# Latent causal attention: steps of one query tile with the exponentials as stationary operand, and the diagonal masked by GpSimd

**Profiler page.** How to read it: one execution, slowest core, us unless ns; L and a number is a source line. 1 busy time by engine, 2 the same in 40 slices (tenths; PEclk the granted TensorE clock), 3 DMA queues, 4 the chain that set the end, 5 groups by cost and what they waited for, 6 DMA issues and landing times.

```text
span 1548.1 us, 29679 instructions; the slowest of 8 cores (1506.6 to 1548.1 us)
## 1 busy us (share of the span) xinstructions
PE 1368.6 (88%) x11214; PEld 755.7 (49%) x11214; DVE 557.2 (36%) x1060; ACT 552.0 (36%) x727; POOL 341.0 (22%) x403
## 2 busy tenths in 40 slices
PE   3999878899998888999998669989989959996997
PEld 1545423444443233333332346767757736774775
DVE  4720476861135767556436621111111101110110
ACT  1842532221135667788888211111111101110111
POOL 3330100356101020110110123222323212331321
PEclk9999999999999899999999779999999989998998
DMA  9999999999999999999999983742653792378246
GB/s 196 214 117 107 125 108 107 174 201 109 130 157 109 107 137 136 154 139 145 133 149 146 276 268 63 209 103 53 165 157 62 207 304 49 63 244 273 48 104 191
DMA packets 66438, 229.76 MB, mean 148 GB/s; under 512 B 12992, under 2 KB 14016, under 8 KB 63872
## 3 DMA queue, kind: packets, MB, share of 16 engines
q0 software_dynamic: 54352, 174.65, 70.4%
q1 hardware_dynamic: 11664, 44.83, 9.7%
q10 hardware_dynamic: 288, 8.39, 1.7%
HBM read 520.39 MB, written 109.31 MB: 407 GB/s over the span
## 4 chain that ended last, share of the span: by engine, by line
PE 71%; DMA 10%; DVE 8%; issue 5%; ACT 4%; POOL 0%; DVEq 0%; another core or an unknown queue 0%; POOLq 0%; ACTq 0%; SPq 0%
PE PO L679 16%; PE PSQ L661 14%; PE PO L492 7%; PE PSQ L317 7%; DMA accT<-wb,N 6%; PE PSQ L469 5%; PE PSQ L426 4%; PE PSQ L405 3%; PE PO L510 3%; DMA N<-wb,N 2%; PE PSQ L430 2%; PE PSQ L373 2%; PE PSQ L422 2%; PE PSQ L434 2%; ACT N L1284 2%
## 5 line engine op out<-in xcount | busy, mean ns | idle before, releaser
L1284 ACT ACTIVATE N<-PSQ 128x1024 bf16<-128x1024 f32 (+1 forms) x320 | 270.1, 897 | 87.8 <-PE PSQ L469 47.3
L1334 ACT ACTIVATE N<-PSQ 128x512 bf16<-128x512 f32 x156 | 93.1, 598 | 523.5 <-PE PSQ L661 523.5
L492 PE MATMUL PO<-N,accT 128*128 128x512 bf16 (+3 forms) x640 | 175.1, 356 | 0.9 <-DVE stg L1023 0.6
L679 PE MATMUL PO<-accT,N 128*128 128x512 bf16 x672 | 155.9, 392 | 22.0 <-DMA accT<-wb,N 22.0
L661 PE MATMUL PSQ<-A,accT 128*128 128x128 bf16 x2688 | 156.5, 221 | 7.1 <-DMA accT<-wb,N 6.2
L1183 DVE TENSOR_SCALAR N<-PO,N 128x512 f32<-128x512 f32 x78 | 55.0, 746 | 297.3 <-PE PO L679 291.0
L661 PEld LDWEIGHTS PSQ<-A,accT 128*128 128x128 bf16 x2688 | 154.6, 99 | 12.5 <-issue 8.3
L1603 POOL DMA_INDIRECT out<-N x39 | 62.7, 1609 | 379.0 <-DVE N L1183 339.4
L679 PE MATMUL PO<-N 128*128 128x512 bf16 x576 | 131.4, 388 | 11.4 <-DMA N<-wb,N 11.4
L469 PE MATMUL PSQ<-N 64*128 64x512 bf16 (+3 forms) x640 | 116.2, 356 | 25.1 <-ACT N L1284 22.0
L661 PE MATMUL PSQ<-A,N 128*128 128x128 bf16 x2304 | 133.4, 220 | 4.8 <-DMA N<-wb,N 4.2
(11 more groups left out here) (272 smaller groups left out, 1683.4 us busy)
## 6 DMA issues: line engine op xcount, KB each, us to landing
wb<-w POOLq DMA_DIRECT2D x16, 4096.0 KB, 101.1
accT<-x SPq DMA_DIRECT2D x16, 512.0 KB, 11.1
out<-accT SPq DMA_DIRECT2D x16, 512.0 KB, 18.8
A<-out SPq DMA_DIRECT2D x16, 512.0 KB, 13.4
out<-A SPq DMA_DIRECT2D x12, 512.0 KB, 19.8
accT<-wb ACTq DMA_DIRECT2D x1, 4096.0 KB, 17.0
N<-wb ACTq DMA_DIRECT2D x1, 4096.0 KB, 31.5
accT<-wb SPq DMA_DIRECT2D x2, 2048.0 KB, 25.6
```

What stands on the lines that cost most here:

```text
L492: ins = pe.matmul(out=PO[pi % 2][:, o * 512 + off:(o + 1) * 512], lhsT=accB[:, kc * 1536 + p * 192 + o * 64:kc * 1536 + p * 192 + o * 64 + ...
L679: ins = pe.matmul(out=SB[half], lhsT=hidT[i % 2][:, kh * 128:(kh + 1) * 128], rhs=W2R[s][:, kh * D + half * 512:kh * D + (half + 1) * 512] ...
L1284: a.activation(out=PT[n % NP].rearrange("p (o n) -> p o n", o=2)[:, :, off:512], in_=PSQ[:, (n % 2) * 1024:(n % 2) * 1024 + 1024].rearrang ...
L1334: a.activation(out=hidT[i % 2][:, n * 512:(n + 1) * 512], in_=QB[n], func=AF.Silu).then_inc(sm["a_silu"], 1)
```

**Timings so far.**

| what | value |
|---|---|
| median of 3 runs | 1537.35 us (1532.43 to 1538.02) |
| span of the profiled execution (core 3) | 1548.1 us |
| spans of the other cores | 1506.6 to 1536.1 us |
| TensorE busy over the span | 1368.6 us, 88% |
| ScalarE busy | 552.0 us, 36% |
| VectorE busy | 557.2 us, 36% |
| GpSimd busy | 341.0 us, 22% |
| expert weight casts (wb<-w) | 16 transfers of 4096 KB, issued from 48.1 to 676.8 us, median 101.1 us to landing |
| share of the 16 DMA engines busy | 1.00 to 1.03 from 800 to 840 us, 0.71 from 840 to 850 us |

**Computes.**

```python
x = x + linear_attention(layernorm(x), Wq, Wk, Wv, Wo)
h = layernorm(x)
q = (rms(h, g1) @ fWq); c = rms(h, g1) @ Wdkv; k = c @ Wuk; v = c @ Wuv      # 16 heads of 64
a = softmax(where(causal, q @ k.T / 8, -1e9))
h2 = h + (a @ v) @ fWo
z = rms(h2, g2)
top2 = top_k(z @ gate_w, 2); gates = softmax(top2)
x = x + h2 + sum(gates[e] * (silu(z @ w1[e]) @ w2[e]) for e in top2)
```

**Patch.** A step is now four units of one query tile; a unit is a pair of heads and one key tile, so there are 272 steps and all exponentials are 1024 wide. The scores of a unit are two matmuls of 128 columns. The product with V has the 128x128 exponentials as the stationary operand and 66 columns moving (64 of V and two of ones), so the outputs have the queries on the partitions; VectorE divides by the sum when it takes six or four heads out. The four mask matmuls of a diagonal step are gone: GpSimd sets the exponentials of a diagonal unit to zero with an affine select, in place. The attention output is transposed on TensorE (item t) instead of the fin items. The items of a tile are cut into parts and put between the steps by a plan, 1.42 parts a step, so that only the last tile's are left behind the last step. The product with V trails by one step more than before.

```diff
-    NSTEP = steps_before(4, 0)
-    STEPS = [(g, p, kc) for g in range(4) for p in range(8) for kc in range(4 * g + 4)]
+    TSTEP = [t * (t + 1) for t in range(NT + 1)]
+    STEPS = [(t, i) for t in range(NT) for i in range(2 * (t + 1))]
+    NSTEP = len(STEPS)
+    def units(n):
+        t, i = STEPS[n]
+        return [((4 * i + x) // (t + 1), (4 * i + x) % (t + 1)) for x in range(4)]
+    def diagonal(n):
+        return [x for x, (p, kc) in enumerate(units(n)) if kc == STEPS[n][0]]
+    def cut_before(n):
+        return sum(len(diagonal(i)) for i in range(n))
...
+    GROUPS = [list(range(0, 4)), list(range(4, 8)), list(range(8, 12)), [12, 13], [14, 15]]
+    GROUP_OF = {t: g for g, ts in enumerate(GROUPS) for t in ts}
+    PARTS = {"t": 2, "y": 8, "zt": 2, "lg": 1, "rank": 1, "tab": 2, "tl": 3, "yl": 6}
+    RATE = 1.42
...
         def scores(n):
-            g, p, kc = STEPS[n]
-            off = max(0, kc - 4 * g) * 128
-            if n >= 2:
-                pe.wait_ge(sm["a_exp"], n - 1)
+            t = STEPS[n][0]
             bank = [PSQ[:, (n % 2) * 1024 + o * 512:(n % 2) * 1024 + (o + 1) * 512] for o in range(2)]
-            for o in range(2):
-                ins = pe.matmul(out=bank[o][:, off:512], lhsT=N1v[64 * o:64 * o + 64, p, kc * 128:(kc + 1) * 128],
-                                rhs=N2q[64 * o:64 * o + 64, p, g * 512 + off:(g + 1) * 512], start=True,
-                                stop=(kc < 4 * g))
-            if kc >= 4 * g:
-                pe.matmul(out=bank[0][:, off:off + 128], lhsT=idnX[0:64, :], rhs=negX[0:64, :], start=False, stop=False)
-                pe.matmul(out=bank[1][:, off:off + 128], lhsT=idn[64:128, :], rhs=neg[64:128, :], start=False, stop=False)
-                pe.matmul(out=bank[0][:, off:off + 64], lhsT=idn[0:64, :], rhs=neg[0:64, 0:64], start=False, stop=True)
-                ins = pe.matmul(out=bank[1][:, off:off + 64], lhsT=idnX[64:128, :], rhs=negX[64:128, 0:64],
-                                start=False, stop=True)
+            us = units(n)
+            for x, (p, kc) in enumerate(us):
+                c = slice(x * 128, (x + 1) * 128)
+                for o in range(2):
+                    ins = pe.matmul(out=bank[o][:, c], lhsT=N1v[64 * o:64 * o + 64, p, kc * 128:(kc + 1) * 128],
+                                    rhs=N2q[64 * o:64 * o + 64, p, t * 128:(t + 1) * 128], start=(x == 0),
+                                    stop=(x == 3))
             ins.then_inc(sm["t_sc"], 1)
         def weighted(n):
-            g, p, kc = STEPS[n]
-            pi = 8 * g + p
-            off = max(0, kc - 4 * g) * 128
-            pe.wait_ge(sm["a_exp"], n + 1)
-            if kc == 0 and pi >= 2:
-                pe.wait_ge(sm["v_on"], pi - 1)
-            if kc == 0 and n > 0 and window(*STEPS[n - 1][:2]):
-                pe.wait_ge(sm["v_ti"], TIDX[window(*STEPS[n - 1][:2])[-1]] + 1)
-            for o in range(2):
-                ins = pe.matmul(out=PO[pi % 2][:, o * 512 + off:(o + 1) * 512],
-                                lhsT=accB[:, kc * 1536 + p * 192 + o * 64:kc * 1536 + p * 192 + o * 64 + 128],
-                                rhs=PT[n % NP][:, o * 512 + off:(o + 1) * 512],
-                                start=(kc == 0), stop=(kc == 4 * g + 3))
+            t = STEPS[n][0]
+            if cut_before(n + 1) > cut_before(n):
+                pe.wait_ge(sm["g_tri"], cut_before(n + 1))
+            for x, (p, kc) in enumerate(units(n)):
+                b = 3 * t + p // 3
+                if kc == 0 and p % 3 == 0 and b >= 2:
+                    pe.wait_ge(sm["v_on"], b - 1)
+                for o in range(2):
+                    at = (2 * (p % 3) + o) * VW
+                    ins = pe.matmul(out=slot_of(b)[:, at:at + VW],
+                                    lhsT=PT[n % NP][:, o * 512 + x * 128:o * 512 + (x + 1) * 128],
+                                    rhs=vOn[:, kc, 2 * p + o, :],
+                                    start=(kc == 0 and p % 3 == 0 and o == 0),
+                                    stop=(kc == t and p in (2, 5, 7) and o == 1))
             ins.then_inc(sm["t_av"], 1)
...
-        for n, (g, p, kc) in enumerate(STEPS):
+        for n in range(NSTEP):
+            pe.wait_ge(sm["a_exp"], n + 1)
             if n + 2 < NSTEP:
-                pe.wait_ge(sm["a_exp"], n + 1)
                 scores(n + 2)
-            weighted(n)
-            if window(g, p) and kc == 3:
-                pe.wait_ge(sm["v_on"], 8 * g + p)
-            for it in items_at(g, p, kc):
-                tail_item(it, PO[(p + 1) % 2][:, (TIDX[it] % 2) * 512:(TIDX[it] % 2) * 512 + 512])
+            if n > 0:
+                weighted(n - 1)
+            for it, part in PLAN.get(n - 1, []):
+                tail_part(it, part)
+        weighted(NSTEP - 1)
+        for it, part in PLAN.get(NSTEP - 1, []):
+            tail_part(it, part)
...
+        def heads_out(t, b):
+            n, nh = 3 * t + b, heads(b)
+            o = slot_of(n)[:, 0:nh * VW].rearrange("p (h c) -> p h c", c=VW)
+            r = rcD[:, 6 * (n % 2):6 * (n % 2) + nh].rearrange("p (h c) -> p h c", c=1)
+            v.wait_ge(sm["t_av"], end_step(t, b) + 1)
+            v.reciprocal(out=r, in_=o[:, :, 64:65]).then_inc(sm["v_rd"], 1)
+            if b == 0 and t >= NO:
+                v.wait_ge(sm["t_ti"], TIDX[("t", t - NO, 0)] + 1)
+            if n == 0:
+                v.wait_ge(sm["t_pj"], len(PJ))
+            v.wait_ge(sm["v_rd"], n + 1)
+            b0, b1 = broadcast_tensor_aps(o[:, :, 0:64], r)
+            v.tensor_tensor(out=OB[t % NO][:, b * 384:b * 384 + nh * 64].rearrange("p (h c) -> p h c", c=64),
+                            in0=b0, in1=b1, op=ALU.mult).then_inc(sm["v_on"], 1)
...
-        for n, (g, p, kc) in enumerate(STEPS):
-            off = max(0, kc - 4 * g) * 128
-            a.wait_ge(sm["t_sc"], n + 1)
+        for n in range(NSTEP):
             if n >= NP:
                 a.wait_ge(sm["t_av"], n - NP + 1)
-            a.activation(out=PT[n % NP].rearrange("p (o n) -> p o n", o=2)[:, :, off:512],
-                         in_=PSQ[:, (n % 2) * 1024:(n % 2) * 1024 + 1024].rearrange("p (o n) -> p o n", o=2)[:, :, off:512],
+            a.wait_ge(sm["t_sc"], n + 1)
+            a.activation(out=PT[n % NP], in_=PSQ[:, (n % 2) * 1024:(n % 2) * 1024 + 1024],
                          func=AF.Exp, scale=0.125).then_inc(sm["a_exp"], 1)
-            if (g > 0 and g < 3 and p == 7 and kc == 3) or (g, p, kc) == (3, 6, 10):
-                gate_exp(g - 1)
-            if g > 1 and 1 <= p <= 4 and kc == 4 * g + 3:
-                square_sum(4 * (g - 1) + p - 1)
-            if g == 1 and 2 <= p <= 5 and kc == 1:
-                square_sum(p - 2)
+            if n in GATE_AT:
+                gate_exp(GATE_AT[n])
+            if n in SQUARE_AT:
+                square_sum(SQUARE_AT[n])
...
-        CASTS = {(0, 2): 9, (0, 6): 10, (1, 1): 11, (1, 6): 12, (2, 2): 13, (2, 6): 14, (3, 1): 15}
-        for qg in range(4):
-            for p in range(8):
-                if (qg, p) in CASTS:
-                    cast_weights(CASTS[(qg, p)])
-                if qg > 0 and 1 <= p <= 4:
...
+        CASTS = {8: 9, 30: 10, 64: 11, 104: 12, 148: 13, 196: 14, 240: 15}
+        RESIDUAL_AT = {min(ENDED[("y", t, 1)] + 5, NSTEP - 1): t for t in range(NT - 1)}
+        for n in range(NSTEP):
+            if n in CASTS:
+                g.wait_ge(sm["t_av"], n)
+                cast_weights(CASTS[n])
+            for x in diagonal(n):
+                g.wait_ge(sm["a_exp"], n + 1)
+                w = PT[n % NP].rearrange("p (o n) -> p o n", o=2)[:, :, x * 128:(x + 1) * 128]
+                g.affine_select(out=w, in_=w, pattern=[[0, 2], [1, 128]], compare_op=ALU.is_ge, fill=0.0, base=0,
+                                channel_multiplier=-1).then_inc(sm["g_tri"], 1)
+            if n in RESIDUAL_AT:
+                residual(RESIDUAL_AT[n])
+        residual(NT - 1)
```

More of the change, by code:

```diff
@@ L251, in build @@
[L251 to L254, removed]
-    TIDX = {it: i for i, it in enumerate(TI)}
[L257 to L275, removed]
@@ new lines, in end_step, with heads, tail_order @@
+    def end_step(t, b):
+        return TSTEP[t] + ((3, 6, 8)[b] * (t + 1) - 1) // 4
+    def heads(b):
+        return 6 if b < 2 else 4
+    GROUPS = [list(range(0, 4)), list(range(4, 8)), list(range(8, 12)), [12, 13], [14, 15]]
+    GROUP_OF = {t: g for g, ts in enumerate(GROUPS) for t in ts}
+    PARTS = {"t": 2, "y": 8, "zt": 2, "lg": 1, "rank": 1, "tab": 2, "tl": 3, "yl": 6}
+    def tail_order():
+        w = []
+        extra = {}
+        for g in range(3):
+            t = GROUPS[g][-1] + 2
+            extra[(t, 0)] = [("rank", g, 0)]
+            for k, at in enumerate(((t, 1), (t + 1, 0), (t + 1, 1), (t + 2, 0))):
+                extra[at] = extra.get(at, []) + [("tab", g, k)]
+        for t in range(NT - 1):
+            w.append(("t", t, 0))
+            w.append(("y", t, 0))
+            if t > 0:
```

(206 more changed lines are left out.)

458 lines of the change are left out of this document (131 added, 327 removed).

**Outcome.** Change in run time: +0.83%.

The changed kernel took 1555.1 us (median of 6 runs) against 1537.68 us for the kernel before (6 runs). The ratio is 1.0083, with a 95% interval of 1.0045 to 1.012: it is slower by 0.8%. The ratio leaves out two disturbed executions of 1590.39 and 1633.67 us, which the median includes. The profile shows core 2, whose span is 1552.6 us; the spans of the other cores are 1502.2 to 1544.0 us.

What follows compares the result with a forecast made beforehand. The prediction took ScalarE's exponentials to bound the attention stage. From 1537 us it took 74 for that stage and 20 for the stretch behind it, and added 17 at the experts: 1460 us, range 1430 to 1500.

Steps and rivals of the forecast that it cites:

- TensorE has to stay below one exponential per step: Attention stage: TensorE's products with V, scores and items need 0.8 to 1.1 us a step, close to ScalarE's pace.
- the 295 forecast: Attention stage: expected at 295 us after the change, 74 less than before.
- ScalarE at 0.935 us per exponential, 273 us of work: Attention stage: 272 full exponentials at 0.935 us make 254 us, plus about 19 us for 15 square sums.
- The reading that ScalarE's idle time before the change lay at diagonal steps and group edges: Attention stage before: ScalarE busy 282 of 369 us, the rest going to diagonal steps and group edges.
- GpSimd's selects are mostly hidden: Diagonal units: 128 selects of twice the width take about 55 us of GpSimd, mostly hidden behind the extra step.
- The stretch behind the last step loses 20 us: Stretch behind the attention stage, 62 us: loses the work of three of the last four tiles, about 20 us.
- 17 us given back because casts and first expert loads overlap the start of the experts: Start of the experts: casts fill the DMA engines until 845 us and overlap it with first expert weights, costing 17 us.
- The way to a slower kernel, weight loads of 0.095 us that do not overlap: Attention stage: unoverlapped weight loads before small matmuls make a step 1.8 us, the kernel about 1645 us; slower given 0.07.

**Why the prediction was wrong.**

The prediction said 1460 us, by an attention stage of 295 us at the pace of ScalarE. The main cause of the miss, and of the slower kernel, is that TensorE ran out of instructions. The change replaces 4 matmuls a full step by 16 short ones, so that the stage issues 4984 matmuls and as many weight loads where there were 2230 of each, and a block of instructions (16.4 KB) is used up in some 8 us, where it lasted 16.7 us before. While the casts of the expert weights fill the DMA engines, blocks arrive late: TensorE stood still 24 times for 1 to 6 us, 58 us in all on core 2, with no wait that the profile shows, and every one of these pauses ended 0.9 to 1.5 us after a block had landed. With the casts moved behind the stage and nothing else changed, the stage took 348.5 us instead of 398.4: 50 us. (The whole kernel then took 1768.0 us, as the experts wait for their weights.) In the kernel before, splitting its matmuls to 128 columns, with the old mask and the old roles, raised the stage from 367.7 to 446.8 us and the kernel by 5.0%; with the casts moved away as well, the stage came back to 380.0 us.

The points one by one:

- **"TensorE has to stay below one exponential per step", and 0.8 to 1.1 us a step suffice.** This is the step that failed. The array time was sized rightly: in a stretch without pauses the scores take 0.33 us, the products with V 0.26 us and the items 0.3 to 0.5 us, 0.90 to 1.11 us a step. But only the array was asked, and not the supply of instructions, although the rows before showed both halves of it: 2230 matmuls in the stage, and DMA engines busy all the time. The profile has no name for the cause; it stands there as "issue", in the middle of groups of matmuls that wait for nothing. Of the 103 us between the 295 forecast and the 398.4 measured, moving the casts took away 50 and cutting the residual add to one column another 27; 26 are left.
- **The granted clock got no term in the sum; it was taken to stay as it was, 0.98.** It was 0.87 in the stage. After a pause of 2.75 us the granted clock stood at 0.50, the lower level of 1.2 GHz, and groups of eight score matmuls took 0.61 us, where they take 0.40 us at 2.4 GHz. The clock followed the pauses: with the casts away and the residual add cut to one column it was 0.97 behind the first 46 us. So the 60 us of pauses without a releaser are not the whole bill.
- **ScalarE at 0.935 us per exponential, 273 us of work.** Nearly right as a floor: in both kernels ScalarE is busy 281 to 282 us in the stage. The stage with the casts moved and without the residual add took 321 us, 26 over the 295 forecast. In that run ScalarE still waited 41 us for scores; it was idle for 15 of the first 46 us, beside the last casts. How the rest divides among VectorE's smaller delays and steps that take TensorE 1.11 us, longer than an exponential, no run separates. The reading that ScalarE's idle time before the change lay at diagonal steps and group edges was only partly right: of 86 us, 38 stood ahead of diagonal steps and 14 ahead of the first full step of a pair of heads, but 33 ahead of other full steps.
- **GpSimd's selects are mostly hidden.** Right: the 128 selects take 0.42 us each, TensorE waits 6.4 us for them in all, and leaving the mask out saved 6 us, no more than the cores differ by. But GpSimd cost something else. Its residual add of 1024 float32 columns (2.35 us, in the kernel before as well) holds some instructions of VectorE, such as one of 0.30 us that then takes 2.48 us, and the new order puts the copy that the projection needs behind it. That is worth 27 us (348.5 to 321.2) with the casts away and about 7 us (398.4 to 391.6) with them. The Trainium skill, SBUF — State Buffer, "SBUF: two separate sides", describes a port pair that GpSimd and certain VectorE instructions take exclusively for a whole instruction. The trace agrees, with 2.48 us beside 2.35 us.
- **The stretch behind the last step loses 20 us.** Nearly: 61.0 to 46.7 us, 14.3 less. Of the four last tiles one is left, but the routing tables stay.
- **17 us given back because casts and first expert loads overlap the start of the experts.** It did not occur: the stage ended later than before and not earlier, the experts' stage is 1.9 us shorter, and TensorE waits 28 us for their weights in it instead of 44. The conflict with the casts had been seen, but on the wrong victim: the data of the experts and not the instructions of TensorE.
- **The way to a slower kernel, weight loads of 0.095 us that do not overlap.** Not seen: eight products with V take 0.26 us from their start to that of the next group, with their eight weight loads. That the kernel came out slower, to which 0.07 was given, had another cause.

The sum of what was measured: -5.4 + 30.7 - 14.3 - 1.9 = +9 us by the medians of the cores, against the +13 us that the ratio of 1.0083 gives for the slowest core.

**What to carry to other kernels.**

Before cutting matmuls into shorter ones, count TensorE's instructions per microsecond beside its columns, and look at what the DMA engines carry at that time: here one block per 16.7 us beside saturated DMA engines went unnoticed, and one per 8 us did not. A pause that the profile puts down to issue, in the middle of a run of matmuls without waits, points to a late block of instructions; an instruction packet that lands about a microsecond before the pause ends shows it. A stage with many short instructions gains from being kept clear of bulk transfers, but they have to go somewhere: here, moved behind the stage, they cost the experts far more (1741 to 1814 us for the kernel) than the 50 to 67 us that the stage gained. A placement with few and long instructions beside the transfers, and without that price, was not tried.

**What the runs showed of the hardware.**

- TensorE's instruction stream goes through the same DMA engines as the data. With those full of the float32 to bf16 casts for most of the stage, a block of 16.4 KB came every 9.6 to 9.9 us on average in three kernels with short matmuls (the changed kernel, the kernel before with its matmuls split, and the changed one with the residual add cut to one column), and TensorE had 18 to 24 pauses over 1 us put down to issue on the profiled core. With the casts moved, the engines 22 to 27% busy over the stage and the same streams, a block came every 7.9 to 8.5 us, and the two or three such pauses left all began before 510 us, while casts still ran. The experts' stage of the changed kernel, with one block per 11.8 us (53 in 623 us) and a DMA share of 0.55, has no wait of TensorE that is put down to issue.
- The Trainium skill, Runtime: NRT & Kernel Launch, Instruction fetch mechanics, says that the sequencer streams its instructions in blocks of 16 KiB through its own DMA queue and that the cost of crossing a boundary is "mostly hidden". The block size agrees with the trace (0.67 MB in 41 packets). The cost does not agree: some 60 us of pauses in one stage of 407 us, so the measurement decides, for a core whose DMA engines are full. In the kernel before, with a block every 16.7 us beside the same casts, no pause is put down to issue and the crossings were hidden.
- A pause of 2 to 3 us cost more than itself: behind a pause of 2.75 us the granted clock stood at 0.50, which shows as 0.61 us in place of 0.40 us for the same eight matmuls, and behind one of 2.11 us it was 0.61 and 0.54 in the next two stretches of 2 us.
- A float32 add of 1024 columns on GpSimd (2.35 us) stretched a bf16 VectorE instruction of 128 columns from 0.30 to 2.48 us, both reading and writing SBUF, and left a copy out of PSUM at its 0.69 us.
